# Three other table fields looked up by one-hot matmul in every batch tile, with the preparation reordered

### Which function is being tuned?

```python
e = jnp.stack([tbl_0[ids[:, 0]], ..., tbl_25[ids[:, 25]]], axis=1)   # (512, 26, 32)
x1 = einsum('bik,bjk,hij->bhk', e, e, W1) + b1[None, :, None]        # W1 (128, 26, 26)
x2 = einsum('bik,bjk,hij->bhk', x1, e, W2) + b2[None, :, None]       # W2 (128, 128, 26)
z = jnp.sum(jnp.concatenate([x1, x2], axis=1), axis=-1)              # (512, 256)
h = jnp.concatenate([z, dense_ctx], axis=1)                          # dense_ctx (512, 16)
h = jnp.maximum(h @ W_top1 + b_top1, 0.0)                            # 272 -> 512
h = jnp.maximum(h @ W_top2 + b_top2, 0.0)                            # 512 -> 256
y = h @ W_top3                                                       # 256 -> 1
```

### What was edited?

The three fields made by one-hot matmul are 13, 19 and 25 in place of 1, 5 and 9, and they are made so in all four tiles, not in tiles 1 to 3 alone. For tile 0 this asks for a broadcast of its ids, a one-hot and a `find_rows(0)`, which stands inside the D products. Two of the four dense products `hd` move behind D and the sums of W1. The load of W1 is issued ahead of that of W2. The copies into SG move from VectorE to ScalarE (`sums_for_g`), as do the zeroing of the second BD (a copy of the first) and the BD copies of tile 0's first two parts. The products of fields 13 to 19 follow their transpose directly, and for tiles 2 and 3 `l1_out(t - 1)` stands before the last part of the fields.

```diff
--- before.py
+++ after.py
...
-    HOT = (1, 5, 9)
+    HOT = (13, 19, 25)
...
-        hotid = sb("hotid", [P, T - 1, NH], fp16)
+        hotid = sb("hotid", [P, T, NH], fp16)
...
-        idsb = sb("idsb", [P, T - 2, NH, P], fp16)
+        idsb = sb("idsb", [P, T - 1, NH, P], fp16)
...
-        dT = late[0:DC, 0:T * P]
+        dT = V[0][0:DC, 0:T, :].rearrange("c t h -> c (t h)")
...
+        sx_ok = sem("sx_ok")
+        bd1_zero = sem("bd1_zero")
...
-        prep = ([("d", 0)] + [("hd", c) for c in range(C1)] + [("w2T", j) for j in range(0, F, W_AT_ONCE)]
-                + [("w1", s) for s in W1_SLOTS] + [("D", j) for j in range(F)])
+        HD_FIRST = C1 // 2
+        prep = ([("d", 0)] + [("hd", c) for c in range(HD_FIRST)] + [("w2T", j) for j in range(0, F, W_AT_ONCE)]
+                + [("D", j) for j in range(F)] + [("w1", s) for s in W1_SLOTS]
+                + [("hd", c) for c in range(HD_FIRST, C1)])
...
-        W2T_AT = 1 + C1
+        W2T_AT = 1 + HD_FIRST
...
+        N_D = N_W2T + F
+        ZERO_AT = 3
+        HI_AT, MID_AT, FIND_AT = 5, 4, HF
...
-        def by_dma(t, lo, hi):
-            return [f for f in range(lo, hi) if t == 0 or f not in HOT]
-        assert HOT[-1] < PARTS[1]
+        def by_dma(lo, hi):
+            return [f for f in range(lo, hi) if f not in HOT]
+        assert HOT[0] >= PARTS[1]
...
         def broad_at(t):
-            return bank[(3, 0, 1)[t - 1]]
+            return bank[(3, 0, 1, 2)[t]]
...
         def found_at(t):
-            return (bank[2], 0) if t == 1 else (bank[5], FOUND)
+            return (bank[2 + t], 0) if t < 2 else (bank[5], FOUND)
...
         def _(sp):
-            sp.dma_start(w2[:, :, :], x["L0_rec_W2"][:, :, :]).then_inc(w2_in, 16)
...
+            sp.dma_start(w2[:, :, :], x["L0_rec_W2"][:, :, :]).then_inc(w2_in, 16)
...
             for t in range(T):
-                    for f in by_dma(t, lo, hi):
+                    for f in by_dma(lo, hi):
...
+            def one_hot(i):
+                if i == 0:
+                    dve.wait_ge(broad_ps, 1)
+                src = broad_at(0)
+                nc.vector.tensor_tensor(OH[0][0:HP, i, :, :],
+                                        src[0:HP, i * P:(i + 1) * P].unsqueeze(1).to_broadcast([HP, HC, P]),
+                                        rowid[0:HP, :].unsqueeze(2).to_broadcast([HP, HC, P]),
+                                        ALU.is_equal).then_inc(onehot_ok, 1)
...
-            for i in range(2):
-                nc.vector.memset(BD[i][:, :, :], 0.0).then_inc(bd_zero, 1)
+            nc.vector.memset(BD[0][:, :, :], 0.0).then_inc(bd_zero, 1)
...
-            nc.vector.tensor_copy(hotid[:, :, :], idx[:, 1:, HOT_AT])
+            nc.vector.tensor_copy(hotid[:, :, :], idx[:, :, HOT_AT])
...
-            link(nc.vector.tensor_tensor(SX_T, w1[:, 0:HF, HF:].rearrange("p a b -> p b a"), w1[:, HF:, 0:HF], ALU.add))
-            full = HF // GA
-            rest = HF - full * GA
-            j2 = (full + 1) * GA - HF
-            nc.vector.tensor_copy(SG[:, 0:full, 0:GA, :], w1[:, 0:full * GA, 0:HF].rearrange(
-                "p (s q) i -> p s q i", q=GA))
-            nc.vector.tensor_copy(SG[:, full, 0:rest, :], w1[:, full * GA:HF, 0:HF])
-            nc.vector.tensor_copy(SG[:, full, rest:GA, :], SX_T[:, 0:j2, :])
-            for s in range(full + 1, JG):
-                j = s * GA - HF
-                nc.vector.tensor_copy(SG[:, s, 0:GA, :], SX_T[:, j:j + GA, :])
-            nc.vector.tensor_copy(SG[:, JG - 1, GA + 1, :], SX_T[:, HF - 1, :])
-            nc.vector.tensor_copy(SG[:, 0:JG - 1, GA:GBLK, :], w1[:, HF:F - 1, HF:].rearrange(
-                "p (s q) i -> p s q i", q=GB))
-            nc.vector.tensor_copy(SG[:, JG - 1, GA, :], w1[:, F - 1, HF:]).then_inc(sg_ready, 1)
+            nc.vector.tensor_tensor(SX_T, w1[:, 0:HF, HF:].rearrange("p a b -> p b a"), w1[:, HF:, 0:HF],
+                                    ALU.add).then_inc(sx_ok, 1)
+            dve.wait_ge(sx_ok, 1)
...
+            for i in range(NH):
+                one_hot(i)
...
+            dve.wait_ge(mid_ok, 1)
+            nc.vector.tensor_tensor(pieces[0:HP, :, :, 2, :], raw[0:HP], pieces[0:HP, :, :, 1, :],
+                                    ALU.subtract).then_inc(pieces_ok, 1)
...
             def side(t, lo):
-                dve.wait_ge(gathered[t][p], 16 * len(by_dma(t, lo, hi)))
+                dve.wait_ge(gathered[t][p], 16 * len(by_dma(lo, hi)))
...
-                if (t == 0 and p < 2) or hi == F:
+                if (t == 0 and p >= 2) or hi == F:
+                    if t == 1:
+                        dve.wait_ge(bd1_zero, 1)
...
-            def one_hot(i):
-                if i == 0:
-                    dve.wait_ge(broad_ps, 1)
-                src = broad_at(1)
-                nc.vector.tensor_tensor(OH[0][0:HP, i, :, :],
-                                        src[0:HP, i * P:(i + 1) * P].unsqueeze(1).to_broadcast([HP, HC, P]),
-                                        rowid[0:HP, :].unsqueeze(2).to_broadcast([HP, HC, P]),
-                                        ALU.is_equal).then_inc(onehot_ok, 1)
...
             def one_hot_late(t):
-                dve.wait_ge(idsb_ok, t - 1)
+                dve.wait_ge(idsb_ok, t)
+                if t == 1:
+                    dve.wait_ge(found_ps, 1)
...
-                    last = nc.vector.tensor_scalar(OH[1][0:HP, :, c, :], idsb[0:HP, t - 2, :, :], rowid[0:HP, c:c + 1],
-                                                   None, ALU.is_equal)
+                    last = nc.vector.tensor_scalar(OH[t > 1][0:HP, :, c, :], idsb[0:HP, t - 1, :, :],
+                                                   rowid[0:HP, c:c + 1], None, ALU.is_equal)
...
             def found(t):
-                dve.wait_ge(found_ps, t)
+                dve.wait_ge(found_ps, t + 1)
...
-                dve.wait_ge(found_ok, t)
+                dve.wait_ge(found_ok, t + 1)
...
             def pairs(t):
-                if t >= 2:
-                    found(t)
...
-                if t == 1:
-                    fields(t, 1)
...
-                    dve.wait_ge(mid_ok, 1)
-                    nc.vector.tensor_tensor(pieces[0:HP, :, :, 2, :], raw[0:HP], pieces[0:HP, :, :, 1, :],
-                                            ALU.subtract).then_inc(pieces_ok, 1)
-                    one_hot(0)
+                    one_hot_late(1)
...
-                    fields(t, 1)
-                if t == 0:
-                    products(t, 1, 2)
-                    for i in range(1, NH):
-                        one_hot(i)
+                    found(t)
+                fields(t, 1)
+                products(t, 1, 2)
...
+                if t >= 2:
+                    l1_out(t - 1)
+                fields(t, 3)
...
-                if t == 2:
-                    products(t, 1, 2)
-                    l1_out(t - 1)
-                fields(t, 3)
-                if t == 3:
-                    products(t, 1, 2)
-                if t in (1, 3):
-                    l1_out(t - 1)
...
-                    products(t, 1, 2)
+                    l1_out(0)
...
             def add_cross():
-                dve.wait_ge(prep_sb, len(prep))
+                dve.wait_ge(prep_sb, N_D)
...
+            def sums_for_g():
+                act.wait_ge(w1_in, 16)
+                sx_t = S[:, SX:SX + HF * HF].rearrange("p (b a) -> p b a", a=HF)
+                full = HF // GA
+                rest = HF - full * GA
+                j2 = (full + 1) * GA - HF
+                nc.scalar.copy(SG[:, 0:full, 0:GA, :], w1[:, 0:full * GA, 0:HF].rearrange(
+                    "p (s q) i -> p s q i", q=GA))
+                nc.scalar.copy(SG[:, full, 0:rest, :], w1[:, full * GA:HF, 0:HF])
+                act.wait_ge(sx_ok, 1)
+                nc.scalar.copy(SG[:, full, rest:GA, :], sx_t[:, 0:j2, :])
+                for s in range(full + 1, JG):
+                    j = s * GA - HF
+                    nc.scalar.copy(SG[:, s, 0:GA, :], sx_t[:, j:j + GA, :])
+                nc.scalar.copy(SG[:, JG - 1, GA + 1, :], sx_t[:, HF - 1, :])
+                nc.scalar.copy(SG[:, 0:JG - 1, GA:GBLK, :], w1[:, HF:F - 1, HF:].rearrange(
+                    "p (s q) i -> p s q i", q=GB))
+                nc.scalar.copy(SG[:, JG - 1, GA, :], w1[:, F - 1, HF:]).then_inc(sg_ready, 1)
...
             def empty(plan, first):
-                    if kind == "D" and j == 0:
+                    if kind == "w2T" and j == 0:
+                        sums_for_g()
+                    if kind == "w2T" and j == HI_AT * W_AT_ONCE:
...
-                    if kind == "D" and j == HF:
+                    if kind == "hd" and j == HD_FIRST:
+                        block_diagonal(0, 0, 2)
+                    if kind == "D" and j == MID_AT:
...
+                            for t in range(1, T):
+                                act.wait_ge(broad_ps, t + 1)
```

(51 more changed lines are left out.)

### What does the profiler show before the change?

One profiled execution on the slowest core, in us unless ns is written; L12 is line 12 of the kernel. 1 busy time (PEld: TensorE's weight loads), 2 busy tenths in 40 slices (PEclk: granted clock), 3 DMA queues, 4 the chain that ended last, 5 costly groups with the idle time before them and its releaser, 6 DMA issues.

```text
span 165.5 us, 3240 instructions
## 1 busy us (share of the span) xinstructions
PE 143.4 (87%) x1222; PEld 133.6 (81%) x1222; DVE 101.0 (61%) x326; ACT 83.7 (51%) x182; POOL 98.4 (59%) x106
## 2 busy tenths in 40 slices
PE   0699899914999999969999998999997099999994
PEld 0246799904999998959999997999997099999993
DVE  6856889996999998599308749900961880000030
ACT  3235889963266913863671545676506114661012
POOL 3777778777777787777777777777776000004000
PEclk9999999996599999999999999999999758999999
DMA  5959100001001211000112110012211000012000
GB/s 84 385 164 241 49 14 16 12 12 20 12 12 30 54 33 41 12 12 17 25 39 53 36 22 12 16 23 50 46 41 16 2 4 0 2 34 63 13 0 0
DMA packets 10726, 7.11 MB, mean 43 GB/s; under 512 B 5044, under 2 KB 10014, under 8 KB 10582
## 3 DMA queue, kind: packets, MB, share of 16 engines
q1 hardware_dynamic: 6982, 5.21, 11.4%
q0 software_dynamic: 3168, 1.66, 5.6%
q10 hardware_dynamic: 560, 0.03, 0.2%
HBM read 5.16 MB, written 0.00 MB: 31 GB/s over the span
## 4 chain that ended last, share of the span: by engine, by line
POOL 57%; issue 18%; PE 11%; SPq 5%; DMA 4%; DVE 2%; ACT 1%
POOL E L347 57%; PE bank L837 4%; PE bank L894 3%; SPq L325 3%; SPq L276 3%; DMA CB<-CB 2%; DMA E<-in_tbl_dram,idx 1%; DMA idx<-in_ids_dram 1%; DVE PT L489 1%; PE bank L855 1%; PE bank L902 1%; PE bank L871 1%; PE bank L882 1%; PE bank L885 1%; DVE BD L447 0%
## 5 line engine op out<-in xcount | busy, mean ns | idle before, releaser
L347 POOL DMA_INDIRECT E<-in_tbl_dram,idx x95 | 95.3, 1003 | 30.4 <-issue 28.6
L837 PE MATMUL bank<-BD,PT 128*105 128x104 f32 x512 | 51.9, 265 | 3.5 <-DVE BD L447 1.8
L837 PEld LDWEIGHTS bank<-BD,PT 128*105 128x105 f32 x512 | 51.0, 181 | 4.5 <-issue 4.5
L489 DVE TENSOR_TENSOR PT<-PT 128x32 f32<-128x32 f32 (+5 forms) x96 | 33.1, 377 | 1.6
L682 ACT COPY CA<-bank 105x416 f32<-105x416 f32 x32 | 16.2, 505 | 16.9 <-PE bank L837 16.9
L682 ACT COPY CB<-bank 105x416 f32<-105x416 f32 x32 | 16.2, 507 | 7.3 <-PE bank L837 7.0
L528 DVE TENSOR_TENSOR late<-bank,hd 128x128 f32<-128x128 f32 x16 | 4.2, 283 | 23.9 <-PE bank L885 23.9
L667 ACT COPY BD<-PT 32x128 f32<-32x128 f32 (+2 forms) x40 | 16.4, 411 | 4.4 <-DVE PT L441 4.0
L441 DVE STREAM_TRANSPOSE PT<-E 128x416 f32<-128x416 f32 (+3 forms) x16 | 9.0, 564 | 10.5 <-DMA E<-in_tbl_dram,idx 10.4
L894 PE MATMUL bank<-late,wt 128*128 128x128 f32 x64 | 9.9, 318 | 5.2 <-DVE late L532 5.1
L646 ACT COPY late<-bank 128x354 f32<-128x354 f32 (+1 forms) x27 | 12.4, 482 | 3.7 <-PE bank L778 2.6
(11 more groups left out here) (88 smaller groups left out, 167.5 us busy)
## 6 DMA issues: line engine op xcount, KB each, us to landing
CA<-in_L_rec_W_dram SPq DMA_DIRECT2D x1, 1664.0 KB, 7.4
E<-in_tbl_dram,idx POOLq DMA_INDIRECT x95, 2.4
wt<-in_W_top_dram SPq DMA_DIRECT2D x2, 512.0 KB
G<-CA SPq DMA_DIRECT2D x20, 32.5 KB
CB<-in_tbl_dram SPq DMA_DIRECT2D x3, 125.0 KB
ws<-in_L_rec_W_dram SPq DMA_DIRECT2D x1, 338.0 KB, 7.6
CA<-CA SPq DMA_DIRECT2D x4, 40.0 KB
CB<-CB SPq DMA_DIRECT2D x4, 40.0 KB
```

The source lines that it names most:

```text
L347: pool.indirect_dma_start(out=E[:, t, f, :], out_offset=None, in_=x[f"tbl_{f}"][:, :], in_offset=bass.IndirectOffsetOnAxis(ap=idx[:, t, f: ...
L489: last = nc.vector.tensor_tensor(PT[:, :, base + off(n):base + off(n) + n], e[:, :, 0:n], e[:, :, n:n + 1].to_broadcast([P, NG, n]), ALU.mult)
L837: last = nc.tensor.matmul(to, PT[:, g, lo:lo + m], BD[t % 2][:, g, :].rearrange("p (q j) -> p q j", q=Q), start=True, stop=True)
```

### How long did it take before?

| | |
|---|---|
| time, median of 3 runs | 168.58 us (168.03 to 168.69) |
| time of the profiled execution | 167.32 us |
| span of its trace | 165.5 us |
| busy: PE / DVE / ACT / POOL | 143.4 / 101.0 / 83.7 / 98.4 us |

### What was expected?

The prediction took GpSimd's gathers to set the end where the change acts. Gains of 5.6 us up to tile 3's moments, 0.8 in their first matmuls and 1.5 in the first stage, about 7.9, gave 160.7 us, between 158.0 and 164.5.

### Faster or slower?

The kernel now needs 6.3% less time.

The changed kernel took 158.62 us (157.12 to 160.75), against 168.63 us (168.03 to 169.43) for the kernel before in the same comparison: a ratio of 0.937, with a 95% interval from 0.928 to 0.947. An execution that is over 1.5% above the fastest of its kernel counts as slow, as the traced one does here: medians are over all executions, ratios and intervals leave the slow ones out, so the two can differ.

What follows compares the result with a forecast made beforehand.

Steps and rivals of the forecast that it cites:

- Step 1: At tile 3's end of the gathers: three fewer gathers let the last one land about 4.0 us earlier, at 124.6.
- Step 2: On TensorE ahead of tile 3's moments: layer 2 follows layer 1 in about 0.5 us, where TensorE idled 4.68 us.
- Step 3: Layer 2 ahead of tile 3's moments: its 16 matmuls take 2.1 us and not 3.75, if no idle stretch slows them.
- tile 3's first matmuls: At the start of tile 3's moments: their first matmuls gain perhaps 0.8 us.
- Step 4: First stage, up to tile 0's moments: fewer gathers allow 4.0 us, ScalarE gets added work, 1 to 2 us are left.
- The rival that was named: First stage: ScalarE's added work starts tile 0's moments over 8 us late, at about 49; about 170.5 us, slower given 0.04.

### Why was the prediction right, and where its terms were off?

The prediction was 160.7 us, between 158.0 and 164.5; measured were 158.62 us, against 168.63 before.

**The main cause.** In the kernel before, TensorE had finished layer 1 of tile 2 at 127.62 us and then waited 4.68 us, since VectorE put tile 3's last transpose, its BD copies and the products of fields 13 to 19 ahead of layer 1's sums; layer 2 then took 3.75 us, at a granted clock of 0.58 between 130 and 134, and tile 3's moments started at 135.84. Everything behind that point takes 28.9 to 30.0 us in all eight traces, so the start of tile 3's moments sets the time. The change moves it to 129.04 in the traced execution: 3.11 us since TensorE comes to that wait earlier, 2.70 from the shorter wait, 0.99 from a faster layer 2. Three gathers fewer alone (their rows left zero) gave 163.03 us against 167.73. The new order for tile 3 alone gave 162.82. Both without the new first stage gave 160.86 against 167.96. The new first stage alone gave 166.97. The three parts overlap: singly they bring 4.7, 4.9 and 0.8 us by the medians (5.9, 4.7 and 0.9 by the ratios), together 10.0 (10.6).

**Step 1, the last gather lands 4.0 us earlier: right in kind, too large.** The last gather was issued at 124.35 and not at 126.29, 1.94 us earlier, since the remaining 92 took 1,025 ns each in that execution and not 1,003. In the changed kernel with the old order put back, with the same 92 gathers at 1,008 ns, it was issued at 122.78, 3.5 us earlier; in the two other kernels with 92, at 124.30 and 123.95. That 4.0 us was worked out from the number removed, at a fixed length; between those traces the length moved the last gather by up to 1.6 us, well over a third of what was forecast.

**Step 2, layer 2 follows layer 1 in about 0.5 us: wrong in the traced execution.** TensorE waited 1.98 us. Layer 1's sums now stand ahead of the last part of the fields, but still behind the last but one, whose gathers came at 125.54, a microsecond after TensorE had ended layer 1 at 124.51. The prediction looked only at the last part, and so took the gathers off this path too early: they still carry 58% of the chain that ended last. The choice of fields has a share in this that the prediction did not price. With field 25 looked up, a single gather, field 24, is left behind the last but one part. With 1, 5 and 9 left out instead, in the kernel with fewer gathers and the new order for tile 3 but the old first stage, two are left; there the last but one part was transposed at 123.90, TensorE went into layer 2 without a wait, and the gathers had left the chain. No run changes the fields alone.

**Step 3, layer 2's 16 matmuls in 2.1 us and not 3.75: right.** They took 2.04 us in four of the traces, after waits of up to 1.49 us, and 2.76 us in the changed kernel's own, after 1.98. With the order put back and all else kept, TensorE waited 4.76 us, the granted clock was 0.50 between 130 and 134, the lower of its two levels (1.2 and 2.4 GHz), and the same matmuls took 3.75 us; from 120 to 126 and from 135 to 145 it was 1.00. So a wait was paid twice here: once as idle time, and again in the clock. The Trainium skill ("TensorE: Matmul & The Clock Gate", section "What's actually happening") says that a gate passes TensorE either the full rate or half of it, by how busy it has lately been; the trace agrees, with these 1.00 and 0.50. The forecast also gave tile 3's first matmuls 0.8 us. That came in the three traces that took the 2.04 us after waits of at most 1.07, which need 28.9 us from the moments' start to the end and not 29.7, but not in the changed kernel's own, with 29.9.

**Step 4, the first stage gives 1 to 2 us on top: too small, and for another reason.** Tile 0's moments started at 38.66 and not at 40.76, 2.1 us earlier, and the lead had grown to 3.1 us when layer 1 of tile 2 ended. That growth fits the clock between 38 and 44 us, 0.72 and not 0.54: an estimated 6 x 0.18 = 1.1 us, which the forecast had not counted. It let the three gathers allow up to 4.0 us there. By themselves they gave nothing at that place: with them alone left out, tile 0's moments started at 41.35, because VectorE there made tile 1's one-hot rows (until 37.3), waited for TensorE's look-up with them, and only then, at 39.95, transposed tile 0's last part and copied it to BD. What moved the start was the new order of the first stage, in which the one-hot rows are made ahead and ScalarE's BD copy is the last to arrive. That order may need the fewer gathers all the same. In the changed kernel's trace the 26th gather was issued at 36.99; had tile 0 to wait for it, BD would be ready at about 40.5, an estimate from the 2.32 us between the last gather's issue and its transpose before (126.29 to 128.61) and the 1.20 us that transpose and copy took here (36.75 to 37.95). No run has the new order with 26 gathers in tile 0. With the three gathers put back behind tile 0 and the old order for tile 3, the new first stage brought 0.8 us, since TensorE lost its lead again waiting for the gathers of tile 1 (4.60 us) and for the sums behind those of tile 3 (4.09 us). With the gathers fewer and tile 3's new order already in, the rest of the change (this order and the choice of fields) brought 2.2 us by the medians, 3.9 by the ratios.

**Why 158.6 and not 160.7.** The traced execution took 160.75 us, but that it meets the forecast of 160.7 so closely is luck. The sum took 7.9 us off 168.58, as 5.6 for the wait and layer 2, 0.8 behind them and 1.5 for the first stage; the traces show 3.7, -0.2 and 3.1, or 6.6 us off 167.32. The other three executions took 157.12 to 159.22, and the two shortest have a mean granted clock of 1.000; none of the kernel before in the later comparisons was above 0.969. Here is the clock in the kernel before (first two lines) and in the traced execution of the changed one, by stretches (start:end, length, busy us and count of PE, PEld, DVE, ACT, POOL, then PEclk, DMA share, GB/s):

```profile
38.00:44.00 6.00, 4.17 (x36) 3.98 (x34) 4.79 (x14) 1.76 (x6) 4.54 (x5) 0.54 0.09 15
130.00:134.00 4.00, 1.71 (x8) 1.74 (x9) 3.83 (x18) 0.00 (x0) 0.00 (x0) 0.58 0.01 2
...
38.00:44.00 6.00, 5.34 (x40) 5.37 (x41) 5.76 (x16) 4.02 (x8) 4.55 (x5) 0.72 0.11 18
126.00:130.00 4.00, 3.51 (x22) 3.54 (x23) 3.79 (x18) 1.97 (x6) 0.00 (x0) 0.70 0.01 4
130.00:134.00 4.00, 4.00 (x36) 3.62 (x36) 1.43 (x3) 1.91 (x5) 0.00 (x0) 0.87 0.01 2
```

The lost clock is 6 x 0.28 + 4 x 0.30 + 4 x 0.13 = 3.4 us, if TensorE had work throughout. Without it, 160.75 becomes an estimated 157.4 us, which is where the executions at 1.000 lie. The prediction counted a gain of clock at tile 3 and none at tile 0, where the stretch from 38 to 44 us stood at 0.54 before. That the clock accounts for the whole spread is not shown: no run holds it up, and the execution of 159.22 us has a mean clock of 0.978, as low as the traced one's 0.979, yet is 1.5 us shorter. What else differs between those two stays open.

**The rival that was named,** that ScalarE's added work starts tile 0's moments 8 us late, did not come about.

```profile
9.60 2.99 ACT L659 COPY BD<-BD 128x3328 f32<-128x3328 f32 x1
...
34.61 3.90 ACT L685 COPY BD<-PT 32x416 f32<-32x416 f32 x8
```

The zeroing of the second BD took 2.99 us, less than the 3.4 that were forecast, and was over long before tile 0's fields were needed. ScalarE was indeed the last to arrive there, at 38.5 us with tile 0's BD, but that is earlier than VectorE's last BD copies in the kernel before, which ended at 40.65.

### What carries over to other kernels?

Where one engine's program feeds two consumers, put the work whose input is already there ahead of the wait for a late transfer: here that alone was worth 4.9 us. A transfer chain that sets the end and work queued behind its last wait overlap, so price them together, not by adding what each brings alone. Time gained in an early stage counts only once no later wait swallows it: the same first stage was worth 0.8 us alone and at least 2.2 us once the gathers were fewer and the sums stood ahead of the last part. And an engine that arrives earlier at an unmoved wait only waits longer, which here cost clock as well.

### What had not been expected of the hardware

The same 92 gathers took 92.7 us busy in one traced execution and 94.3 us in another, the longer with single ones at 1.70 and 1.66 us beside the usual 0.94 to 0.95 us, which moved the last one by 1.6 us. After a wait of 1.58 us ahead of tile 0's moments the granted clock was 0.72 from 38 to 44 us in the changed kernel's trace. Three other kernels with the same first stage waited 1.59 or 1.60 us there, and had 0.75 once and 1.00 twice: a short wait may or may not have cost the clock. What made single gathers longer was not tried.
